# Stacked score operands copied from SBUF to SBUF instead of by way of DRAM

## Chip, cores, metric

One core of one Trainium2 chip. The metric is the time of one execution of the whole program on the device, in microseconds (us); less is better.

## What is computed

A decoder of two layers over x of 4 x 1024 x 256 with a context of 4 x 77 x 256: each layer has a mixing step, a step that looks at the context, and a feed-forward step, each with a residual and a layer norm. The change touches the first step alone, causal self-attention with 16 heads of 16 elements:

```python
qkv = x @ in_proj_w.T + in_proj_b
q, k, v = jnp.split(qkv, 3, axis=-1)          # each [4, 1024, 16, 16]
scores = jnp.einsum('bqhd,bkhd->bhqk', q, k) * d ** (-0.5)
scores = jnp.where(_mask(s)[None, None], -jnp.inf, scores)
attn = jax.nn.softmax(scores, axis=-1)
ctx = jnp.einsum('bhqk,bkhd->bqhd', attn, v).reshape(b, s, e)
return ctx @ out_proj_w.T + out_proj_b
```

## The kernel before

The program runs its stages one after another; `stage_self_attention` is the second, after the constants are loaded. It works on 4 batches of 1024 tokens, and in each batch on 4 groups of 4 heads, 16 groups G in all.

**Parts and stacks.** A float32 value of q or k is split into three bfloat16 parts (`part[0]` high, `part[1]` middle, `part[2]` low). A score is then one bfloat16 matmul whose contraction has 96 rows: six blocks of 16 rows, in which the parts of Q stand as high, high, high, middle, middle, low and those of K as high, middle, low, high, middle, high. Such an arrangement of one head is a stack, held in `Qs` and `Ks` with the rows on partitions 0 to 95, the group, the head and the token along them.

**Row blocks.** The projections come in four row blocks n of 128 rows: n = 0 and 1 are Q and K of heads 0 to 7 (groups 0 and 1), n = 2 and 3 those of heads 8 to 15 (groups 2 and 3). Each is made in two halves of 512 tokens. For each half TensorE projects (`project_qk`, L626), ScalarE writes the high part (`split_high`, L419), VectorE what is left (`split_middle`, L498), and GpSimd the middle and low parts (`split_rest`, L356 and L357), which counts `rest_split`. There is one buffer of each part for Q and one for K, so blocks 2 and 3 overwrite blocks 0 and 1.

**From parts to stacks.** All these transfers are issued by SyncE, in the order of its program. `store_parts` (L303) writes a row block's parts to a DRAM tensor `parts_d`, six transfers of 64 rows; `load_stack` (L316) waits until they are there and loads a group's stack, six transfers of 16 to 48 rows of 8 KB; a load that repeats a part reads it with a broadcast. Into a stack that an earlier batch used, it loads only when that batch's scores of the group are done (`t_done`). ScalarE writes into a part buffer only when its former content is stored (L416, L418).

**The loop.** For each group and each of 12 steps k, TensorE makes the transposed scores of 4 heads (`scores`, L719), ScalarE the exponentials (`exponent`, L453), GpSimd masks the diagonal blocks (L387), and TensorE weighs the values (`weigh`, L734). `scores` uses three PSUM banks in turn: a score waits for the exponential of the third score before it. The row maxima that the exponentials need are found ahead: `piece` (L702) makes score pieces of a later group, VectorE takes their maxima (`maxima`, L513), TensorE transposes them (L643), and ScalarE's queue copies them into three rows of `Qs` (`place_maxima`, L466). Pieces of group G+1 and G+2 are spread over the steps of G by `pieces_at`; those of a new group begin at step 8, two groups ahead, and the first waits for `stacked` of that group (L696). The projections of the next batch are spread likewise by `job_at`: row blocks 0 and 1 in steps 7 to 11 of a batch's group 1, blocks 2 and 3 in steps 5 to 10 of its group 2. Every engine works off its own list strictly in order.

**The start.** For batch 0 all jobs of `FIRST_JOBS` come ahead of the loop: the turning of x, blocks 0 and 1, the values, blocks 2 and 3. TensorE then makes the pieces of group 0; VectorE has the four halves of blocks 2 and 3 in its list ahead of the first maxima. GpSimd fills the constant rows of `Ks` (L378) and of `V` (L380, L381) after the last split, and TensorE waits for these before the first scores.

Of the kernel before, what the change touches and what calls it, by code (L numbers as in the profile page):

```python
# [8 lines left out]
BF16 = mybir.dt.bfloat16  # L9
# [7 lines left out]
B, S, D = 4, 1024, 256  # L17
# [11 lines left out]
HD0 = D // H0  # L29
GH = 4  # L30
NG = H0 // GH
# [76 lines left out]
NP, NS, GROUPS = len(PIECES), len(PV_STEPS), B * NG  # L108
# [118 lines left out]
def stage_self_attention(nc, env, A):  # L227

    with ExitStack() as ctx:
        sem = ctx.enter_context(semaphores(nc))  # L230
        sb = lambda n, s, d=F32: ctx.enter_context(nc.sbuf_tensor(n, s, d))
        Qs = sb("Qs", [P, NG, GH, S], BF16)
        Ks = sb("Ks", [P, NG, GH, S], BF16)
        V = sb("V", [P, 2, TB, H0, 32])
        PT = sb("PT", [P, 3, GH, 512])
        part = [sb(f"part{k}", [P, 2, S], BF16) for k in range(3)]
# [13 lines left out]
        shift = sb("shift", [P, TB])  # L250
        banks = env.banks
        psO = banks[:, 6, :]
        parts_d = env.parts_d

        x_loaded = env.x_loaded
        ones_set = sem("a_ones_set")
# [2 lines left out]
        dve_kept = sem("a_dve_kept")  # L259
        high_split = sem("a_high_split")  # L260
        rest_split = sem("a_rest_split")
        parts_out = [sem(f"a_parts_out{n}") for n in range(4)]
        stacked = [sem(f"a_stacked{g}") for g in range(NG)]
        s_done = sem("a_s_done")
        s_maxed = sem("a_s_maxed")
# [14 lines left out]

        ORDER = (0, 2, 1, 3)

        HM_RUNS = ((0, 0, 0, 1, 3), (0, 3, 1, 1, 2), (1, 3, 0, 2, 1), (1, 5, 0, 1, 1))
        L_RUNS = ((0, 5, 2, 1, 1), (1, 0, 0, 3, 1))

        def scores_at(G, k, h):

# [6 lines left out]
        with nc.Block() as block:  # L294
            @block.sync
            def _(sp):
                def store_parts(b, n):

                    sp.wait_ge(rest_split, 8 * b + 2 * n + 2)
                    for kind in range(3):  # L300
                        for half in range(2):
                            g = 2 * (n // 2) + half
                            sp.dma_start(parts_d[b:b + 1, g, n % 2, kind].rearrange("o d h n -> (o h) d n"),  # L303
                                         part[kind][64 * half:64 * half + 64, n % 2, :]).then_inc(parts_out[n], 16)

                def load_stack(b, g):

                    for n in (2 * (g // 2), 2 * (g // 2) + 1):
                        sp.wait_ge(parts_out[n], 96 * (b + 1))
                    if b > 0:  # L310
                        sp.wait_ge(t_done, GH * NS * (NG * (b - 1) + g + 1))
                    for qk_no, place, kind, n, times in HM_RUNS + L_RUNS:
                        src = parts_d[b:b + 1, g, qk_no, kind:kind + n].rearrange("o k d h n -> o (k d) (h n)")
                        if times > 1:
                            src = src.broadcast_to((times, n * HD0, GH * S))
                        sp.dma_start((Qs, Ks)[qk_no][HD0 * place:HD0 * (place + n * times), g, :, :], src).then_inc(stacked[g], 16)  # L316

                store_parts(0, 0)
                store_parts(0, 1)
                load_stack(0, 0)  # L320
                load_stack(0, 1)
                store_parts(0, 2)
                store_parts(0, 3)
                load_stack(0, 2)
                load_stack(0, 3)
                for b in range(B):
                    if b > 0:
                        load_stack(b, 3)
                    if b < B - 1:
                        store_parts(b + 1, 0)  # L330
                        store_parts(b + 1, 1)
                        load_stack(b + 1, 0)
                        load_stack(b + 1, 1)
                    if b < B - 1:
                        store_parts(b + 1, 2)
                        store_parts(b + 1, 3)
                        load_stack(b + 1, 2)
                sp.wait_ge(nm_loaded, 48 * GROUPS)

            @block.gpsimd  # L340
# [63 lines left out]
            @block.scalar  # L404
            def _(act):
                def keep_x(b, c, half):

                    act.wait_ge(job_done, JOB_NO[("x", b, c, half)] + 1)
                    act.activation(xT[:, c, half * 512:half * 512 + 512], banks[:, job_bank(("x", b, c, half)), :], ACT.Copy).then_inc(act_kept, 1)

                def split_high(b, n, half):

                    m = ORDER[n]
                    act.wait_ge(job_done, JOB_NO[("qk", b, n, half)] + 1)
                    if half == 0 and n >= 2:
                        act.wait_ge(parts_out[n - 2], 96 * (b + 1))  # L416
                    if half == 0 and n < 2 and b > 0:
                        act.wait_ge(parts_out[n + 2], 96 * b)  # L418
                    act.activation(part[0][:, n % 2, 512 * half:512 * half + 512], banks[:, job_bank(("qk", b, n, half)), :],  # L419
                                   ACT.Identity, bias=env.b_in[:, m:m + 1]).then_inc(high_split, 1)  # L420

                def keep_v(b, i):

                    act.wait_ge(job_done, JOB_NO[("v", b, i)] + 1)
                    act.activation(V[:, b % 2, 2 * i:2 * i + 2, :, 0:HD0], banks[:, job_bank(("v", b, i)), :].rearrange(
                        "p (t h d) -> p t h d", t=2, d=HD0), ACT.Copy).then_inc(act_kept, 1)

                def keep_at(b, c, half):

                    act.wait_ge(job_done, JOB_NO[("at", b, c, half)] + 1)  # L430
                    act.activation(aT[:, c, half * 512:half * 512 + 512], banks[:, job_bank(("at", b, c, half)), :],
                                   ACT.Identity, bias=env.b_in[:, 4 + c:5 + c]).then_inc(act_kept, 1)

                def keep(job):

                    if job and job[0] == "x":
                        keep_x(*job[1:])
                    if job and job[0] == "qk":
                        split_high(*job[1:])
                    if job and job[0] == "v":  # L440
                        keep_v(*job[1:])
                    if job and job[0] == "at":
                        keep_at(*job[1:])

                def exponent(G, k, h):

                    c, j = PV_STEPS[k]
                    n = 512 * (c + 1) - max(512 * c, P * j)
                    K = NS * G + k
                    act.wait_ge(t_done, GH * K + h + 1)  # L450
                    if h == 0 and K >= 3:
                        act.wait_ge(pv_done, K - 2)
                    act.activation(PT[:, K % 3, h, 0:n], scores_at(G, k, h)[:, 0:n], ACT.Exp, scale=HD0 ** -0.5).then_inc(exp_done, 1)  # L453

                def normal(b, t):

                    if t == 0:
                        act.wait_ge(rstd_done, b + 1)
                    act.activation(env.X[:, TB * b + t, :], env.X[:, TB * b + t, :], ACT.Identity, scale=rstd[:, t:t + 1],
                                   bias=shift[:, t:t + 1]).then_inc(x_done, 1)  # L460

                def place_maxima(G):

                    act.wait_ge(dve_kept, kept_by_dve(JOB_NO[("maxima", G)] + 1))
                    for s in range(3):
                        act.dma_start(Qs[ROWS + s:ROWS + s + 1, G % NG, :, :].rearrange("o h (t q) -> o (h t) q", q=P),  # L466
                                      nmT[GH * TB * s:GH * TB * (s + 1), :]).then_inc(nm_loaded, 16)

                for job in FIRST_JOBS:
                    keep(job)  # L470
                place_maxima(0)
                for G in range(GROUPS):
                    for k in range(NS):
                        if k == 9 and G < GROUPS - 1:
                            place_maxima(G + 1)
                        for h in range(GH):
                            exponent(G, k, h)
                            if h == 2:
                                keep(job_at(G, k))
                        if G % NG == 1 and G > NG and k >= 4:  # L480
                            normal(G // NG - 1, k - 4)
                for job in LAST_JOBS:
                    keep(job)
                for t in range(TB):
                    normal(B - 1, t)
# [126 lines left out]
            def _(pe):  # L612
# [79 lines left out]
                def piece(G, i):  # L692

                    t, heads, k0, k1, stride = PIECES[i]
                    if i == 0:
                        pe.wait_ge(stacked[G % NG], 96 * (G // NG + 1))  # L696
                    if NP * G + i >= 3:
                        pe.wait_ge(s_maxed, NP * G + i - 2)
                    o = piece_at(G, i)
# [1923 lines left out]
def decoder(nc, A, out):  # L2623
    env = Env()
    with ExitStack() as ctx:
# [6 lines left out]
        env.amax = sb("amax", [P, NT])  # L2632
        with ExitStack() as c1:
            sb1 = lambda n, s, d=F32: c1.enter_context(nc.sbuf_tensor(n, s, d))
            env.parts_d = nc.dram_tensor("parts_d", [B, NG, 2, 3, HD0, GH, S], BF16, kind="Internal").ap()
            env.ps = env.banks[:, 0:4, :].rearrange("p a n -> p (a n)")
            sem1 = c1.enter_context(semaphores(nc, "in_"))
            env.x_loaded = [sem1(f"x_loaded{b}") for b in range(B)]
# [51 lines left out]
```

## Time and profile before

| | us |
|---|---|
| median of 3 runs | 2623.63 (2623.6 to 2623.95) |
| profiled execution | 2627.24 |
| its span, first to last instruction | 2625.5 |
| busy in the span: TensorE | 1916.4 |
| VectorE | 1755.6 |
| ScalarE | 1062.3 |
| GpSimd | 691.1 |

The hardware profiler records one execution. A span's idle time is put down to the event that ended it, so a wait names the engine or the transfer that came last. In the rows PE is TensorE's matmuls, DVE VectorE, ACT ScalarE, POOL GpSimd, SP SyncE; SPq and ACTq are their queues, whose transfers' issue is shown, not their travel. L702 is line 702 of the kernel. The granted clock is TensorE's, as a share of 2.4 GHz. DMA is the mean busy share of the 16 DMA engines.

### The profile page before, as it was taken

What the parts mean: (1) busy time and instruction counts of PE and PEld (TensorE: products, weight loads), DVE (VectorE), ACT (ScalarE), POOL (GpSimd) and SP (SyncE); (2) the same over time, 40 slices, a digit from 0 to 9 for tenths busy, and PEclk for the clock granted to TensorE, in tenths of its full rate; (3) what the DMA queues carried; (4) which work ended last, traced back from release to release, by engine and by line L of the source; (5) the groups of instructions that cost most, each with busy time, mean ns of one, the idle gap of its engine ahead of it and who ended that gap; (6) DMA issues with size and microseconds to landing.
All of it is one profiled execution on the core that took longest, in us unless ns stands there. A gap on an engine that the chain in (4) does not pass through costs nothing. (4 is left out here: it accounts for less than half of the span.)

```text
span 2625.5 us, 32407 instructions
## 1 busy us (share of the span) xinstructions
PE 1916.4 (73%) x8952; PEld 1099.9 (42%) x8952; DVE 1755.6 (67%) x4001; ACT 1062.3 (40%) x2993; POOL 691.1 (26%) x992
## 2 busy tenths in 40 slices
PE   4798989989955999994987679688710101788887
PEld 2343444534343666663432237444300001555554
DVE  1776758768422777775469687566558883887886
ACT  1265656656722555552366221011232421333332
POOL 4122131221100111110024105222334000555554
PEclk8799999999987999996999789899765555898998
DMA  5304132041014000001000000000030001000000
GB/s 138 87 31 93 27 78 70 25 95 29 2 69 154 1 1 0 0 0 36 0 0 0 0 0 0 16 0 0 8 69 0 1 1 19 7 10 10 12 10 16
DMA packets 55677, 73.29 MB, mean 28 GB/s; under 512 B 19591, under 2 KB 44408, under 8 KB 52244
## 3 DMA queue, kind: packets, MB, share of 16 engines
q1 hardware_dynamic: 47652, 70.72, 10.1%
q10 hardware_dynamic: 7920, 1.29, 0.4%
q8 instruction: 50, 0.82, 0.1%
q14 instruction: 55, 0.45, 0.1%
HBM read 47.89 MB, written 23.72 MB: 27 GB/s over the span
## 5 line engine op out<-in xcount | busy, mean ns | idle before, releaser
L513 DVE TENSOR_REDUCE nm<-banks 128x1 f32<-128x512 f32 (+3 forms) x608 | 370.0, 657 | 180.7 <-PE banks L706 154.6
L453 ACT ACTIVATE PT<-banks 128x512 f32<-128x512 f32 (+3 forms) x768 | 345.5, 493 | 240.4 <-PE banks L719 232.0
L1463 PE MATMUL banks<-XT,wguT 128*128 x576 | 257.4, 607 | 59.5 <-ACTq L1607 25.5
L702 PE MATMUL banks<-Ks,Qs 96*128 96x512 bf16 (+3 forms) x768 | 238.0, 341 | 65.8 <-DMA Ks<-parts_d 54.0
L719 PE MATMUL banks<-Qs,Ks 99*128 99x512 bf16 (+3 forms) x768 | 251.8, 334 | 15.4 <-ACT PT L453 10.1
L1463 PEld LDWEIGHTS banks<-XT,wguT 128*128 128x128 f32 x576 | 111.0, 195 | 205.5 <-issue 188.3
L1136 ACT ACTIVATE Pr<-banks,nmx 128x77 f32<-128x77 f32 x512 | 158.9, 329 | 90.1 <-DVE nmx L1010 87.3
L387 POOL TENSOR_SCALAR_AFFINE_SELECT PT<-PT 128x512 f32<-128x512 f32 x128 | 81.2, 635 | 423.5 <-ACT PT L453 423.5
L2371 PE MATMUL banks<-wguT,h_xqT 128*128 128x352 f32 x512 | 167.5, 482 | 0.4 <-ACT h_xqT L2450 0.3
L734 PE MATMUL banks<-PT,V 128*32 128x512 f32 (+3 forms) x1536 | 165.6, 503 | 0.1
L1185 PE MATMUL banks<-G,xnT 128*128 (+2 forms) x384 | 151.8, 519 | 0.9 <-ACT xnT L1145 0.9
L719 PEld LDWEIGHTS banks<-Qs,Ks 99*128 99x128 bf16 x768 | 74.0, 99 | 179.9 <-ACT PT L453 120.9
L1217 PE MATMUL banks<-VW,PrT 128*128 (+3 forms) x640 | 144.8, 381 | 0.0
L2418 PE MATMUL banks<-wdT,h_hqT 128*128 128x256 f32 (+1 forms) x384 | 122.1, 471 | 19.3 <-ACT h_hqT L2459 17.4
L1217 PEld LDWEIGHTS banks<-VW,PrT 128*128 128x128 f32 (+1 forms) x640 | 119.1, 190 | 15.7
L2371 PEld LDWEIGHTS banks<-wguT,h_xqT 128*128 128x128 f32 x512 | 98.7, 198 | 62.4 <-issue 16.2
L702 PEld LDWEIGHTS banks<-Ks,Qs 96*128 96x128 bf16 x768 | 77.8, 101 | 111.3 <-DMA Ks<-parts_d 55.7
L2130 PE MATMUL banks<-ident,g_W 128*128 128x128 f32 (+2 forms) x36 | 9.3, 422 | 150.1 <-POOL g_W L2123 80.0
L2408 PE MATMUL banks<-ctx,path 77*128 (+1 forms) x96 | 18.6, 309 | 135.7 <-DMA path<-path_d 135.2
L1136 ACT ACTIVATION_READ_ACCUMULATOR Pr<-banks,nmx 128x1 f32 x512 | 106.9, 209 | 0.0
L2418 PEld LDWEIGHTS banks<-wdT,h_hqT 128*128 128x128 f32 (+1 forms) x384 | 83.1, 231 | 54.5 <-ACT h_hqT L2459 28.9
L706 PE MATMUL banks<-mask_qk,identb 128*128 128x128 bf16 x512 | 105.4, 230 | 0.0
(349 smaller groups left out, 3942.5 us busy)
## 6 DMA issues: line engine op xcount, KB each, us to landing
parts_d<-part SPq DMA_DIRECT2D x96, 128.0 KB
Qs<-parts_d SPq DMA_DIRECT2D x16, 384.0 KB
Ks<-parts_d SPq DMA_DIRECT2D x16, 384.0 KB
vw_d<-vws SPq DMA_DIRECT2D x32, 154.0 KB
VW<-vw_d SPq DMA_DIRECT2D x4, 1152.0 KB
X<-in_x_dram SPq DMA_DIRECT2D x4, 1024.0 KB, 11.0
Qs<-parts_d SPq DMA_DIRECT2D x16, 256.0 KB
Ks<-parts_d SPq DMA_DIRECT2D x16, 256.0 KB
```

The source lines that it names most:

```text
L453: act.activation(PT[:, K % 3, h, 0:n], scores_at(G, k, h)[:, 0:n], ACT.Exp, scale=HD0 ** -0.5).then_inc(exp_done, 1)
L513: dve.tensor_reduce(out, a, AX.X, ALU.max, negate=True).then_inc(s_maxed, 1)
L702: mm = pe.matmul(o[:, a * stride:a * stride + k1 - k0], Qs[0:ROWS, G % NG, h, t * P:(t + 1) * P], Ks[0:ROWS, G % NG, h, k0:k1], start=True ...
L706: mm = pe.matmul(o[:, e - P:e], env.identb[:], env.mask_qk[:], start=False, stop=True, skip_group_check=True)
L719: mm = pe.matmul(o[:, 0:q1 - q0], Ks[0:ROWSM, G % NG, h, j * P:(j + 1) * P], Qs[0:ROWSM, G % NG, h, q0:q1], start=True, stop=True)
L734: mm = pe.matmul(psO[32 * h:32 * h + 32, q0 - 512 * c:512], V[:, (G // NG) % 2, j, GH * (G % NG) + h, :], PT[:, K % 3, h, 0:q1 - q0], star ...
L1136: ins = act.activation(Pr[:, u, h * KV:(h + 1) * KV], psS[:, u, k, (h - h0) * KV:(h - h0 + 1) * KV], ACT.Exp, bias=nmx[:, u, h:h + 1], acc ...
L1185: mm = pe.matmul(psS[:, u, k, 0:(h1 - h0) * KV], xnT[:, u, c, :], g, start=c == 0, stop=c == CH - 1)
L1217: mm = pe.matmul(psY[:, 0:D], PrT[0:w, u, c, :], v, start=c == 0, stop=c == KC - 1)
L1463: mm = pe.matmul(ps[:, m, :], env.wguT[:, c, k, m * P:(m + 1) * P], env.XT[:, c, bass.ds(BLK * b, BLK)], start=c == 0, stop=c == CH - 1)
L2371: mm = pe.matmul(ps[:, 2 * k + half, 0:HALF], xqT[:, u, c, :], env.wguT[:, c, k, half * HALF:(half + 1) * HALF], start=c == 0, stop=c == C ...
L2418: mm = pe.matmul(ps[:, Y, 0:D], hqT[0:w, u, c, :], env.wdT[0:w, c, :], start=c == 0, stop=c == M1 - 1)
```

## The change

The DRAM tensor `parts_d`, the stores and the loads are gone. SyncE copies each 16-row block of a stack straight from the part buffer, one transfer per head and block: 24 for the Q stack of a group as soon as its Q parts are split, 24 for the K stack as soon as its K parts are. SyncE goes through the groups in order, batch by batch. The part buffers are now the sources of these copies, so ScalarE's waits ahead of `split_high` are on whole stacks: before blocks 2 and 3 on stacks 0 and 1 of the same batch, before blocks 0 and 1 of the next batch on stacks 2 and 3. `STACK` is the count that a stack's 48 transfers add to its semaphore.

```diff
@@ the order of the parts in a stack
-        HM_RUNS = ((0, 0, 0, 1, 3), (0, 3, 1, 1, 2), (1, 3, 0, 2, 1), (1, 5, 0, 1, 1))
-        L_RUNS = ((0, 5, 2, 1, 1), (1, 0, 0, 3, 1))
+        PLACES = ((0, 0, 0, 1, 1, 2), (0, 1, 2, 0, 1, 0))
+        STACK = 16 * 2 * 6 * GH
@@ SyncE
-                def store_parts(b, n):
-
-                    sp.wait_ge(rest_split, 8 * b + 2 * n + 2)
-                    for kind in range(3):
-                        for half in range(2):
-                            g = 2 * (n // 2) + half
-                            sp.dma_start(parts_d[b:b + 1, g, n % 2, kind].rearrange("o d h n -> (o h) d n"),
-                                         part[kind][64 * half:64 * half + 64, n % 2, :]).then_inc(parts_out[n], 16)
-
-                def load_stack(b, g):
-
-                    for n in (2 * (g // 2), 2 * (g // 2) + 1):
-                        sp.wait_ge(parts_out[n], 96 * (b + 1))
-                    if b > 0:
-                        sp.wait_ge(t_done, GH * NS * (NG * (b - 1) + g + 1))
-                    for qk_no, place, kind, n, times in HM_RUNS + L_RUNS:
-                        src = parts_d[b:b + 1, g, qk_no, kind:kind + n].rearrange("o k d h n -> o (k d) (h n)")
-                        if times > 1:
-                            src = src.broadcast_to((times, n * HD0, GH * S))
-                        sp.dma_start((Qs, Ks)[qk_no][HD0 * place:HD0 * (place + n * times), g, :, :], src).then_inc(stacked[g], 16)
...
+                def stack(b, g):
+
+                    for qk_no in range(2):
+                        n = 2 * (g // 2) + qk_no
+                        sp.wait_ge(rest_split, 8 * b + 2 * n + 2)
+                        if b > 0 and qk_no == 0:
+                            sp.wait_ge(t_done, GH * NS * (NG * (b - 1) + g + 1))
+                        for place, kind in enumerate(PLACES[qk_no]):
+                            for h in range(GH):
+                                row = 64 * (g % 2) + HD0 * h
+                                sp.dma_start((Qs, Ks)[qk_no][HD0 * place:HD0 * place + HD0, g, h, :],
+                                             part[kind][row:row + HD0, qk_no, :]).then_inc(stacked[g], 16)
+
+                for g in range(NG):
+                    stack(0, g)
+                for b in range(1, B):
+                    for g in range(NG):
+                        stack(b, g)
                 sp.wait_ge(nm_loaded, 48 * GROUPS)
@@ ScalarE, split_high
                     if half == 0 and n >= 2:
-                        act.wait_ge(parts_out[n - 2], 96 * (b + 1))
+                        act.wait_ge(stacked[0], STACK * (b + 1))
+                        act.wait_ge(stacked[1], STACK * (b + 1))
                     if half == 0 and n < 2 and b > 0:
-                        act.wait_ge(parts_out[n + 2], 96 * b)
+                        act.wait_ge(stacked[2], STACK * b)
+                        act.wait_ge(stacked[3], STACK * b)
@@ TensorE, piece
                     if i == 0:
-                        pe.wait_ge(stacked[G % NG], 96 * (G // NG + 1))
+                        pe.wait_ge(stacked[G % NG], STACK * (G // NG + 1))
```

## Rows read from the trace of the kernel before

**Rows 1.** Stage table: stretch, length, busy us (instructions) per engine, clock, DMA share, GB/s.
```profile
100.00:742.00 642.00, 582.17 (x4079) 275.02 (x4079) 439.87 (x860) 395.13 (x864) 145.60 (x195) 0.97 0.21 51
```

**Rows 2.** Waits of TensorE to 740 us: waiter, awaited; total us, times, longest.
```profile
PE banks L702 <- DMA Ks<-parts_d: 54.0, 4, 29.1
```

**Rows 3.** Timeline of TensorE: start, us, line, operation [idle before <- its cause].
```profile
71.80 0.29 PE L702 MATMUL banks<-Ks,Qs 96*128 96x128 bf16 x1 [29.05 <-DMA Ks<-parts_d]
...
100.39 0.59 PE L719 MATMUL banks<-Qs,Ks 99*128 99x512 bf16 x1 [4.03 <-DMA Qs<-nmT]
...
218.04 0.29 PE L702 MATMUL banks<-Ks,Qs 96*128 96x128 bf16 x1 [9.19 <-DMA Ks<-parts_d]
...
382.59 0.29 PE L702 MATMUL banks<-Ks,Qs 96*128 96x128 bf16 x1 [7.84 <-DMA Ks<-parts_d]
...
547.29 0.29 PE L702 MATMUL banks<-Ks,Qs 96*128 96x128 bf16 x1 [7.95 <-DMA Ks<-parts_d]
```

**Rows 4.** Timeline of SyncE's issues: start, us that the issues took, line, transfers.
```profile
29.06 9.88 SPq L303 DMA_DIRECT2D parts_d<-part  x12
...
48.35 1.48 SPq L316 DMA_DIRECT2D Qs<-parts_d  x2
...
173.36 11.71 SPq L303 DMA_DIRECT2D parts_d<-part  x12
...
339.26 12.12 SPq L303 DMA_DIRECT2D parts_d<-part  x12
...
503.87 12.13 SPq L303 DMA_DIRECT2D parts_d<-part  x12
```

**Rows 5.** Stretches of a store and a load tail, columns as in rows 1.
```profile
38.00:46.00 8.00, 4.74 (x12) 1.76 (x10) 1.41 (x2) 1.27 (x2) 3.47 (x4) 1.00 0.26 102
216.00:232.00 16.00, 13.96 (x85) 6.57 (x86) 7.55 (x13) 6.93 (x16) 4.12 (x6) 0.81 0.21 80
```

**Rows 6.** SyncE's issue costs, by tile or line (min/median/max ns), then timeline.
```profile
L316 SPq DMA_DIRECT2D Ks<-parts_d x48: 407/418/1736, 49.9 to 597.4; - x48
...
L836 SPq DMA_DIRECT2D vw_d<-bo x4: 244/250/253, 758.5 to 759.4; - x4
...
L2614 SPq DMA_DIRECT2D out_dram<-vt_xo x32: 332/332/382, 2268.1 to 2622.7; - x32
...
758.50 1.12 SPq L836 DMA_DIRECT2D vw_d<-bo  x4
...
1682.64 7.40 SPq L1731 DMA_DIRECT2D r_lam<-in_L_attn_decay_dram  x16
```

**Rows 7.** Tile nmT: ns per issue on ScalarE's queue, and issue to landing.
```profile
L466 ACTq DMA_DIRECT2D Qs<-nmT x48: 510/609/1397, 96.7 to 691.2; - x48
...
DMA to landing us min/median/max: 1.8/2.2/6.7
```

**Rows 8.** Timeline of ScalarE around the row blocks' splits.
```profile
48.35 1.27 ACT L419 ACTIVATE part<-banks,b_in 128x512 bf16<-128x512 f32 x2 [6.43 <-DMA parts_d<-part]
...
177.85 0.27 ACT L453 ACTIVATE PT<-banks 128x128 f32<-128x128 f32 x1
...
199.25 0.69 ACT L419 ACTIVATE part<-banks,b_in 128x512 bf16<-128x512 f32 x1 [1.12 <-PE banks L626]
...
219.54 0.60 ACT L453 ACTIVATE PT<-banks 128x512 f32<-128x512 f32 x1 [10.06 <-PE banks L719]
...
365.15 0.69 ACT L419 ACTIVATE part<-banks,b_in 128x512 bf16<-128x512 f32 x1 [1.12 <-PE banks L626]
...
529.75 0.69 ACT L419 ACTIVATE part<-banks,b_in 128x512 bf16<-128x512 f32 x1 [1.12 <-PE banks L626]
```

**Rows 9.** Timelines of VectorE and then GpSimd at the start.
```profile
49.07 1.41 DVE L498 SCALAR_TENSOR_TENSOR rest<-banks,b_in,part 128x512 f32<-128x512 f32 x2 [6.29 <-ACT part L419]
...
72.87 21.94 DVE L513 TENSOR_REDUCE nm<-banks 128x4 f32<-128x512 f32 x38 [22.39 <-PE banks L706]
...
52.37 1.15 POOL L357 TENSOR_TENSOR part<-rest,part 128x512 bf16<-128x512 f32 x1
53.58 13.75 POOL L378 MEMSET Ks<- 32x16384 bf16 x1
...
69.02 0.31 POOL L381 MEMSET V<- 128x128 f32 x1
```

More of the change, by code:

```diff
@@ L252, in stage_self_attention @@
         psO = banks[:, 6, :]
-        parts_d = env.parts_d
         x_loaded = env.x_loaded
@@ L261, in stage_self_attention @@
         rest_split = sem("a_rest_split")
-        parts_out = [sem(f"a_parts_out{n}") for n in range(4)]
         stacked = [sem(f"a_stacked{g}") for g in range(NG)]
@@ L318, in _ @@
[L318 to L337, printed above, removed]
+                def stack(b, g):
[9 more added lines that the diff above has]
+                                             part[kind][row:row + HD0, qk_no, :]).then_inc(stacked[g], 16)
@@ L2634, in decoder @@
             sb1 = lambda n, s, d=F32: c1.enter_context(nc.sbuf_tensor(n, s, d))
-            env.parts_d = nc.dram_tensor("parts_d", [B, NG, 2, 3, HD0, GH, S], BF16, kind="Internal").ap()
             env.ps = env.banks[:, 0:4, :].rearrange("p a n -> p (a n)")
```

## The prediction

> **What bounds the kernel now.** Only the self-attention stage is touched, so I read the stage table first: from 100 to 742 us TensorE is busy 582.17 of 642 us, in lockstep with ScalarE and VectorE [rows 1]. Next the waits of TensorE. The one that concerns this change is the wait of the score pieces (L702) for a group's stacked operands: 54.0 us in four waits [rows 2]. In order of time they are 29.05 us at the start and 9.19, 7.84 and 7.95 us, one in each of batches 0 to 2, when the next batch's group 0 is first needed [rows 3]. Whatever the change does, it cannot win more than this 54.0 us.
>
> Then SyncE (SP), which issues all these transfers: it begins to store parts 29.06 us into the span and can begin to load only at 48.35; the later batches' stores begin at 173.36, 339.26 and 503.87 [rows 4]. Here the store and its round trip, about 19 us, stand ahead of every load. The transfers themselves are not fast: 102 GB/s while parts are stored, 80 GB/s at the tail of a stack load, with a quarter of the DMA engines busy [rows 5].
>
> **What the change removes.** The 96 stores and their landings go, so SP starts filling stacks as soon as the first row block's parts are split (29.06 us in the first batch) instead of 19 us later. The wait of ScalarE for stored parts (L416, L418) goes as well.
>
> **What it adds.** A stack took 6 loads; now it takes 2 x 6 x 4 = 48 transfers of 16 rows x 2 KB, 32 KB each, all issued by SP, one after another. The price of an issue decides everything. The nearest rows: 16-row loads of the same stack, median 418 ns each; 16 small loads in a row, 7.40 us, so 0.46 us from one to the next [rows 6]. I take 0.46 us, because these too are plain copies of at most 48 rows queued back to back on SP. Below stands the shortest run of issues, 4 in 1.12 us or 0.28 us each, single-row copies, and 0.33 us for an output store issued alone [rows 6]. Above stands the only copy from SBUF to SBUF in the trace, the maxima on ScalarE's queue: 609 ns median [rows 7], with a gap between two some 0.64 us. So the pitch p lies between 0.28 and 0.64 us. Can the movers keep the pace? 32 KB at the 80 to 102 GB/s of [rows 5] take 0.41 to 0.32 us, less than 0.46, so issue sets the pace. The last transfer lands 2.2 us after its issue, the median of the maxima's copies [rows 7].
>
> One stack therefore takes 48 x 0.46 = 22 us of SP, and two stacks issued back to back are complete 95p + 2.2 = 45.9 us after the first begins.
>
> **What it moves.** This is the step that counts. Before, the part buffers were free again as soon as they were stored. Now the parts of row blocks 2 and 3 may overwrite those of 0 and 1 only when stacks 0 and 1 have landed entirely: ScalarE's split_high waits for 96 transfers. It waits in ScalarE's own queue, and behind it stand the exponentials (L453). TensorE's scores() needs the exponentials of three scores back, so it stops two or three matmuls later; VectorE's split_middle stands in its queue ahead of the next maxima. In [rows 8] ScalarE's idle time of 10.06 us follows TensorE's 9.19 us stop within a microsecond: these engines do not run far apart. So I count the wait at its full length.
>
> *Batches 1 to 3.* SP begins at 173.36; stack 1 may be overwritten, since the last exponential of the group that used it starts at 177.85 [rows 8], before SP comes to it. Both stacks are complete at 173.36 + 45.9 = 219.3. ScalarE comes to row block 2 at 199.25 [rows 8], so it waits 20.0 us. Stack 0 alone is complete about 22 us earlier, at 197.2, before TensorE asks for it at 208.9, so the old wait of 9.19 us disappears. Net +10.9 us. The other two in the same way: 339.26 + 45.9 - 365.15 = 20.0, less 7.84, gives +12.2; 503.87 + 45.9 - 529.75 = 20.0, less 7.95, gives +12.1.
>
> *The start.* SP begins at 29.06; stack 0 lands at about 53, so TensorE can start its pieces some 18 us sooner than at 71.80 [rows 3]. But the gain is not kept. VectorE's list of first jobs has the four halves of row blocks 2 and 3 ahead of the first maxima, and they wait for ScalarE, which waits for stacks 0 and 1: 29.06 + 45.9 = 75.0. TensorE fills its three banks and stops. From ScalarE's restart the four halves take 6.0 us: in the old trace the second half's rest is released at 52.37 + 1.15 = 53.5 after a start at 48.35, and the fourth half needs that buffer and 0.75 us more [rows 8, 9]. VectorE's 38 maxima then begin at 81.0 instead of 72.87 [rows 9]: +8.1 us. They take 21.94 us, and the first scores follow. GpSimd's filling of the constant rows of Ks (13.75 us, L378) and of V also shifts, from an end at 69.3 to about 98, still before the first scores, which move from 100.4 [rows 3] to about 108; that cover is 10 us wide, and each us beyond it would come on top.
>
> *Costed at nothing.* Stacks 2 and 3 of a batch: their SP work starts when the batch's earlier groups end, and their pieces come at least a whole group later (642 us for 16 groups [rows 1], 40 us each), against 22 us of issue. The new wait for stacks 2 and 3 before the next batch's first split falls about a group after they land. SP has no other work in this stage, and the maxima's own transfers leave from ScalarE's queue mostly outside the 46 us in which stacks move.
>
> **Sum.** 8.1 + 10.9 + 12.2 + 12.1 = +43.3 us. In general it is 4 x 95p less what four old waits and the scheduled times give back, so 380p - 131.5 us; it is nought at p = 0.346 us. The profiled execution took 2627.24 us (span 2625.5); the unprofiled median is 2623.63, 3.6 us less, and the difference is carried over to it: **2667 us**. Neighbouring pitches: 0.42 gives +28 (2652), 0.52 gives +66 (2690). Work that TensorE does ahead of a stop may give back about 1 us per batch.
>
> The Trainium skill, page "DMA: Bandwidth & Descriptors", section "Rules for kernel authors", speaks against the change: small transfers should be coalesced, since under 64 KB one pays mostly overhead, and the page's fit has a fixed cost of about 2 us per transfer. Taken as a cost of each transfer one behind the other, that would be, as an estimate, 380 x 2.1 - 131.5 = +666 us. The rows show otherwise: three copies to Qs are issued some 0.6 us apart and each lands 2.2 us after its own issue [rows 7], so the fixed part overlaps.
>
> **The rivals.**
> 1. *Copies within SBUF are dear to issue.* If the maxima's row is the right one, p = 0.64 and two stacks need 63 us: +112 us, 2735 us. For it: it is the only SBUF-to-SBUF copy here. Against: it has 32 short pieces on another engine's queue. Anything that makes the transfers themselves slower than 0.46 us has the same effect.
> 2. *Issue is cheap: faster.* At p = 0.28 two stacks are complete in 28.8 us, ScalarE waits only 2.9 us in each batch and the maxima begin at about 64 us: -25 us, 2599 us. It decides below 0.346 us. For it: the 0.25 and 0.33 us rows [rows 6]. Against: these are single-row copies or issues standing alone; of the stack loads to Ks none took under 0.407 us.
> 3. *ScalarE's wait is hidden.* If TensorE had enough queued work, only the start (+8.1) and the old waits (-25.0) would count: -17 us, 2607 us. Against: three score banks, as said.
> 4. *No overlap.* At 2.2 us per transfer: 380 x 2.2 - 131.5 = +704 us, 3328 us. The skill's rule named above is of this kind.
>
> **How the numbers follow.** Forecast (p from 0.42 to 0.52, 2652 to 2690): 0.64. Rival 1: 0.22. Rival 2: 0.06. Rival 3: 0.04. Rival 4: 0.02. A pitch near 0.346, no change: 0.02. The range 2640 to 2736 takes in the forecast, its neighbour p = 0.39 and rival 1, 0.86 in all. The chances are counted against 0.2%, some 5 us, about what a measurement of this kernel can tell from no change: faster 0.10, same 0.02, slower 0.88.
>
> **What would show it.** In the new profile: 768 SP copies with a mean near 0.42 us; no wait of TensorE for Ks beyond the first; ScalarE waiting about 20 us three times at split_high for the stack transfers; the first maxima near 81 us; the stages behind self-attention unchanged. It is wrong if the issue pitch is off, or if ScalarE's waits do not show up in TensorE's.

## The result, and the profile after

| | us |
|---|---|
| before, median of 4 runs | 2623.61 (2620.47 to 2623.95) |
| after, median of 4 runs | 2733.27 (2728.68 to 2735.41) |
| ratio after to before | 1.0427, 95% interval 1.041 to 1.0444 |
| profiled execution after, its span | 2733.46, 2731.7 |

The kernel became 109.7 us slower. A loss of 43 us was forecast, so the direction came and the size did not.

SyncE's timeline answers to [rows 4]. Columns: start, us that the issues took, line, transfers.

```profile
28.92 15.88 SPq L305 DMA_DIRECT2D Qs<-part  x24
44.84 15.11 SPq L305 DMA_DIRECT2D Ks<-part  x24
60.00 15.43 SPq L305 DMA_DIRECT2D Qs<-part  x24
75.47 15.12 SPq L305 DMA_DIRECT2D Ks<-part  x24
...
198.24 15.55 SPq L305 DMA_DIRECT2D Qs<-part  x24
...
244.16 15.12 SPq L305 DMA_DIRECT2D Ks<-part  x24
```

Each line is the Q or the K half of one stack, 24 copies in 15 to 16 us. SP begins at 28.92 us as in the old trace at 29.06, but stacks 0 and 1 are issued only by 90.6 us, 62 us later. In batch 1 the same takes from 198.24 to 259.3. From 28.92 to 60.00 there are 48 issues, 0.65 us each with one slow issue among them; from 44.84 to 60.00 there are 24, 0.632 us each.

What one issue costs (min/median/max ns) answers to [rows 6]; below it, from issue to landing, to [rows 7].

```profile
L305 SPq DMA_DIRECT2D Qs<-part x384: 507/589/1988, 28.9 to 721.2; - x192
L305 SPq DMA_DIRECT2D Ks<-part x384: 507/589/1354, 44.8 to 737.0; - x192
...
DMA to landing us min/median/max: 1.8/2.0/3.4
```

An issue takes 589 ns, and some 43 ns pass to the next. It is not the transfers that take so long: between 36 and 60 us the DMA engines are busy to a share of 0.23 and move 51 GB/s (first line; columns as in rows 1), less than in [rows 5]. They wait for SP. The second line is the whole loop and answers to [rows 1].

```profile
36.00:60.00 24.00, 6.59 (x16) 2.65 (x14) 0.00 (x0) 0.36 (x1) 0.00 (x0) 0.75 0.23 51
126.00:854.00 728.00, 586.14 (x4079) 274.79 (x4079) 438.57 (x860) 394.55 (x864) 145.84 (x195) 0.91 0.13 30
```

TensorE's busy time in the loop is what it was, 586.14 against 582.17 us, and so is that of the other engines; the stretch grew from 642 to 728 us. The granted clock of the stretch fell from 0.97 to 0.91, but by the busy time this is worth some 4 us at most; the rest is waiting.

ScalarE's waits, and then its timeline at the four places where it waited (operation [idle before <- its cause]), answer to [rows 8].

```profile
ACT part L396 <- DMA Ks<-part: 169.7, 4, 55.7
```

```profile
92.09 2.42 ACT L396 ACTIVATE part<-banks,b_in 128x512 bf16<-128x512 f32 x4 [55.73 <-DMA Ks<-part]
...
260.73 0.69 ACT L396 ACTIVATE part<-banks,b_in 128x512 bf16<-128x512 f32 x1 [37.74 <-DMA Ks<-part]
...
453.61 0.69 ACT L396 ACTIVATE part<-banks,b_in 128x512 bf16<-128x512 f32 x1 [38.21 <-DMA Ks<-part]
...
649.27 0.69 ACT L396 ACTIVATE part<-banks,b_in 128x512 bf16<-128x512 f32 x1 [38.05 <-DMA Ks<-part]
```

The idle time stands in the brackets. Before row block 2 of each batch ScalarE stands for stacks 0 and 1: 55.73 us at the start, then 37.74, 38.21 and 38.05 us. Behind it stand the exponentials, and TensorE's waits (waiter, awaited; total us, times, longest) show where that goes; compare [rows 2].

```profile
PE banks L696 <- ACT PT L430: 117.9, 20, 35.9
PE banks L679 <- DVE nm L490: 44.7, 16, 35.1
PE banks L679 <- DMA Ks<-part: 18.8, 1, 18.8
```

The old wait for Ks is down from 54.0 to 18.8 us, once; in its place TensorE waits 35.9 us at the longest for an exponential (117.9 us in 20 waits, 10.1 us before) and 35.1 us at the start for VectorE's maxima.

The start in VectorE's timeline, against [rows 9], and in TensorE's, against [rows 3]:

```profile
92.81 1.41 DVE L475 SCALAR_TENSOR_TENSOR rest<-banks,b_in,part 128x512 f32<-128x512 f32 x2 [62.49 <-ACT part L396]
...
98.03 21.84 DVE L490 TENSOR_REDUCE nm<-banks 128x4 f32<-128x512 f32 x38
```

```profile
61.38 0.29 PE L679 MATMUL banks<-Ks,Qs 96*128 96x128 bf16 x1 [18.79 <-DMA Ks<-part]
...
98.77 0.50 PE L679 MATMUL banks<-Ks,Qs 96*128 96x384 bf16 x1 [35.08 <-DVE nm L490]
...
126.05 0.59 PE L696 MATMUL banks<-Qs,Ks 99*128 99x512 bf16 x1 [3.65 <-DMA Qs<-nmT]
```

TensorE has stack 0 at 61.38 instead of 71.80, makes three pieces and stops until 98.77. VectorE's maxima, behind the splits of row blocks 2 and 3, begin at 98.03 instead of 72.87, and the first scores at 126.05 instead of 100.39.

### The profile page after: what moved, and what is told of

Its sections match the earlier page's. It is cut to its first block and busy times, and to the rows that moved or that the text cites. A ratio compares the mean times of both kernels' runs of the same rounds, so it can differ in the third digit from the quotient of the medians.

```text
span 2731.7 us, 32979 instructions
## 1 busy us (share of the span) xinstructions
PE 1915.1 (70%) x8952; PEld 1095.0 (40%) x8952; DVE 1754.8 (64%) x4001; ACT 1061.2 (39%) x2993; POOL 690.7 (25%) x992
## 5 line engine op out<-in xcount | busy, mean ns | idle before, releaser
L696 PE MATMUL banks<-Qs,Ks 99*128 99x512 bf16 (+3 forms) x768 | 252.0, 334 | 121.9 <-ACT PT L430 117.9
L475 DVE SCALAR_TENSOR_TENSOR rest<-banks,b_in,part 128x512 f32<-128x512 f32 x32 | 23.8, 746 | 188.2 <-ACT part L396 185.8
L1194 PEld LDWEIGHTS banks<-VW,PrT 128*128 128x128 f32 (+1 forms) x640 | 119.1, 190 | 15.7
L2385 PE MATMUL banks<-ctx,path 77*128 (+1 forms) x96 | 18.9, 313 | 135.7 <-DMA path<-path_d 135.2
```

The source lines that it names most:

```text
L696: mm = pe.matmul(o[:, 0:q1 - q0], Ks[0:ROWSM, G % NG, h, j * P:(j + 1) * P], Qs[0:ROWSM, G % NG, h, q0:q1], start=True, stop=True)
L1194: mm = pe.matmul(psY[:, 0:D], PrT[0:w, u, c, :], v, start=c == 0, stop=c == KC - 1)
```

## Experiments

Theory A says: SP's issue price, 0.63 us a copy, times the 96 copies that ScalarE's wait covers, is the whole loss. Rivals are that the copies burden the engines or the memory (B), that bytes or rows set the price (C), and, for the old kernel, that the way through DRAM is slow as such (D).

**The price by itself.** A small stage of its own behind self-attention of the kernel before issues plain copies in series, each form awaited before the next.

```diff
+                for i in range(16):
+                    sp.dma_start(dram_in[i], src[0:16, 0, :]).then_inc(landed[0], 16)
...
+                    sp.dma_start(dst[0:16, i, :], src[16:32, 0, :]).then_inc(landed[1], 16)
...
+                    sp.dma_start(dst[16:32, i, :], dram_in[i]).then_inc(landed[2], 16)
...
+                    sp.dma_start(dst[32:48, i, 0:128], src[16:32, 0, 0:128]).then_inc(landed[3], 16)
...
+                    sp.dma_start(dst[64:128, i, :], src[0:64, 0, :]).then_inc(landed[5], 16)
```

The five forms of the diff are L2642 (SBUF to DRAM), L2645 (within SBUF), L2648 (DRAM to SBUF), L2651 (rows of 256 B within SBUF) and L2657 (64 rows within SBUF). L2663 issues four copies as in L2645, each awaited before the next, and L2670 sixteen such copies from ScalarE's queue. The time of the whole, 2721.72 us in one run, holds the added stage and is not compared.

> The kernel before the change with a small stage of its own behind self-attention that issues plain copies in series, each form waited for before the next: 16 rows x 2 KB from SBUF to DRAM, SBUF to SBUF, DRAM to SBUF; 16 rows x 256 B, 16 x 8 KB, 64 x 2 KB and 128 x 8 KB within SBUF; 16 x 2 KB one at a time; the same from ScalarE's queue. Theory A, an issue has a price for source and destination both in SBUF, whatever the length and number of rows: about 0.59 us for every form within SBUF, 0.42 us from DRAM, 0.5 us when issued alone. Theory C, the bytes or rows set the pace: 16 rows x 256 B well under 0.59 us, 64 rows above it.

SyncE's timeline, then the price of one issue by line (min/median/max ns), then three stretches of it (the last columns are DMA share and GB/s):

```profile
746.02 7.24 SPq L2642 DMA_DIRECT2D m_dram_in<-m_src  x16
754.52 10.08 SPq L2645 DMA_DIRECT2D m_dst<-m_src  x16
766.00 7.25 SPq L2648 DMA_DIRECT2D m_dst<-m_dram_in  x16
774.73 9.99 SPq L2651 DMA_DIRECT2D m_dst<-m_src  x16
...
792.96 10.13 SPq L2657 DMA_DIRECT2D m_dst<-m_src  x16
```

```profile
L2645 SPq DMA_DIRECT2D m_dst<-m_src x16: 584/589/607, 754.5 to 764.0; - x16
L2648 SPq DMA_DIRECT2D m_dst<-m_dram_in x16: 308/420/422, 766.0 to 772.8; - x16
...
L2670 ACTq DMA_DIRECT2D m_dst<-m_src x16: 540/611/611, 825.0 to 834.5; - x16
...
L2663 SPq DMA_DIRECT2D m_dst<-m_src x4: 507/527/556, 817.3 to 823.1; - x4
```

```profile
755.00:764.00 9.00, 0.00 (x0) 0.00 (x0) 0.00 (x0) 0.00 (x0) 0.00 (x0) 0.50 0.21 47
766.00:773.00 7.00, 0.00 (x0) 0.00 (x0) 0.00 (x0) 0.00 (x0) 0.00 (x0) 0.50 0.26 62
793.00:802.00 9.00, 0.00 (x0) 0.00 (x0) 0.00 (x0) 0.00 (x0) 0.00 (x0) 0.50 0.78 178
```

Sixteen copies with DRAM at either end take 7.24 and 7.25 us, 0.45 us each; sixteen within SBUF take 10.08 us, 0.63 us each. With rows of 256 B it is 9.99 us, with four times the rows 10.13 us: so within SBUF neither the bytes nor the rows of copies up to 128 KB count, and theory C falls for them. The same issue pace moves 47 GB/s with 16 rows and 178 GB/s with 64. Awaited one by one an issue takes 527 ns, and on ScalarE's queue 611 ns. Four copies of 16 x 8 KB have a median of 590 ns, too; four of 128 x 8 KB, 1 MB each, have 990 ns, the only form that is much dearer. With an end in DRAM only 16 rows of 2 KB were tried here.

**Half as many copies in batches 1 to 3.**

```diff
-                            for h in range(GH):
+                            for h in range(GH if b == 0 else 2):
...
```

> The changed kernel, but in batches 1 to 3 only heads 0 and 1 of each group are copied into the stacks (heads 2 and 3 keep batch 0's operands, that part of the computation is left out): 24 transfers a stack instead of 48. Theory A, the number of issues sets the wait: two stacks are complete 47 x 0.63 + 2 = 32 us after the first issue, ScalarE comes 26 us after it, so its wait falls from 38 to 6 us in each of the three batches: 2733 - 96 = 2637 us. If the wait came from something else than the number of issues it stays at 38 us, 2733 us.

SyncE's timeline in batch 1, then ScalarE at row block 2 and its waits in all (total us, times, longest):

```profile
198.23 7.46 SPq L309 DMA_DIRECT2D Qs<-part  x12
...
221.74 7.54 SPq L309 DMA_DIRECT2D Ks<-part  x12
```

```profile
230.74 0.69 ACT L400 ACTIVATE part<-banks,b_in 128x512 bf16<-128x512 f32 x1 [7.74 <-DMA Ks<-part]
```

```profile
ACT part L400 <- DMA Ks<-part: 78.9, 4, 55.7
```

The time is 2637.14 us in one run, 96.1 us less than after the change (or 90 us, if one allows for the kernel before, which ran 5.8 us shorter beside this one). ScalarE's wait fell from 37.74 to 7.74 us; without the 55.7 us at the start, where nothing was left out, the three later waits come to 23.2 us instead of 114.0. The bytes were halved as well, but by the price table they do not count at this size: the number of issues sets the wait.

**The parts doubled.** Everything of the change is kept, but row blocks 2 and 3 have buffers of their own.

```diff
-        part = [sb(f"part{k}", [P, 2, S], BF16) for k in range(3)]
+        part = [sb(f"part{k}", [P, 4, S], BF16) for k in range(3)]
...
-                    if half == 0 and n >= 2:
-                        act.wait_ge(stacked[0], STACK * (b + 1))
-                        act.wait_ge(stacked[1], STACK * (b + 1))
-                    if half == 0 and n < 2 and b > 0:
-                        act.wait_ge(stacked[2], STACK * b)
-                        act.wait_ge(stacked[3], STACK * b)
+                    if half == 0 and b > 0:
+                        act.wait_ge(stacked[2 * (n // 2)], STACK * b)
+                        act.wait_ge(stacked[2 * (n // 2) + 1], STACK * b)
...
```

> The changed kernel with two buffers of each part for Q and two for K, so blocks 2 and 3 no longer overwrite what stacks 0 and 1 are copied from (for room, what is left after the high part has one buffer, in batch 0 a second one inside the attention outputs). Theory A, ScalarE's wait for whole stacks carries the loss: all of it goes. The copies stay at 0.63 us each, stack 0 lands 47 x 0.63 + 2 = 32 us after its first issue: 61 us at the start, so the maxima begin some 11 us sooner than before the change, and about 205 us in batch 1 on the old scale, ahead of the 209 at which TensorE asks, so the three old waits (25 us) go too: 2623.6 - 36 = 2588 us. Theory B, the 768 copies themselves burden the engines or the memory: near 2733 still.

VectorE at the start, and TensorE's waits for stacks:

```profile
42.03 0.75 DVE L476 SCALAR_TENSOR_TENSOR at<-banks,b_in,part 128x512 f32<-128x512 f32 x1 [0.97 <-ACT part L397]
61.22 21.94 DVE L491 TENSOR_REDUCE nm<-banks 128x4 f32<-128x512 f32 x38 [18.43 <-PE banks L684]
```

```profile
PE banks L680 <- DMA Ks<-part: 23.9, 3, 18.9
```

2584.37 us, 0.9869 of the kernel before in the same series (95% interval 0.9852 to 0.9885), and 149 us less than the change with single buffers, or 143 us if each is taken against the kernel before of its own series (2617.79 here, 2623.61 above). The 768 copies and their price are all still there, and what they cost by themselves is less than what the old path cost: the loss stands in ScalarE's wait, and theory B falls. The splits of blocks 2 and 3 are done by 43 us, the maxima begin when stack 0 is there, at 61.22, and TensorE's waits for stacks are 18.9 us at the start and 5.0 us in all the rest.

**The wait alone.** The kernel before, its way through DRAM kept, with the new wait.

```diff
-                        act.wait_ge(parts_out[n - 2], 96 * (b + 1))
+                        act.wait_ge(stacked[0], 96 * (b + 1))
+                        act.wait_ge(stacked[1], 96 * (b + 1))
...
-                        act.wait_ge(parts_out[n + 2], 96 * b)
+                        act.wait_ge(stacked[2], 96 * b)
+                        act.wait_ge(stacked[3], 96 * b)
```

> The kernel before the change, by way of DRAM, but with ScalarE's wait ahead of blocks 2 and 3 (and 0 and 1) on the whole stacks, as in the changed kernel. Theory A: stacks 0 and 1 land some 55 us after the first store; at the start the maxima begin some 15 us later, and in each of three batches ScalarE waits about 30 us where TensorE waited 8 to 9: some +75 us, about 2700 us. Theory B, the wait is harmless: 2624 us.

ScalarE's waits for stacks, then VectorE's first maxima and TensorE's first scores:

```profile
ACT part L421 <- DMA Ks<-parts_d: 142.1, 4, 48.3
```

```profile
92.01 21.85 DVE L515 TENSOR_REDUCE nm<-banks 128x4 f32<-128x512 f32 x38
...
130.23 0.59 PE L721 MATMUL banks<-Qs,Ks 99*128 99x512 bf16 x1 [13.84 <-DMA Qs<-nmT]
```

2712.02 us, 1.0352 of before (1.0335 to 1.0369): the wait alone, with every stack still loaded by way of DRAM, costs 94 us. The expectation was 75. The three later waits, 142.1 less 48.3 us, are about the 30 us each that were expected; the start is what was underestimated. The maxima begin 19 us later than before, not 15, and then TensorE waits 13.84 us for the maxima's copies into `Qs`, where it waited 4.03 [rows 3]. These copies leave ScalarE's queue at 116.67 us, while SyncE issues the loads of stacks 2 and 3 (110.98 to 119.1), and the slowest of them lands 12.1 us after its issue. If those loads held it up, which is read from the overlap in time alone, some 10 of the 94 us come from ScalarE's wait only indirectly: it moved the loads into the way of the maxima. What releases the parts, and when, is worth more than which way they travel.

**The old loads on all engines.** What were the old waits, then, of 29.05 and 8 to 9 us [rows 3]? The Trainium skill, page "DMA: Bandwidth & Descriptors", section "Why a DMA increments its semaphore by 16 and not by 1", says that such a transfer is split over as many engines, up to 16, as divide the slowest dimension of both sides. The trace agrees: the store of [rows 5], whose outermost count in DRAM is 4, keeps a share of 0.26, 4.2 of 16 engines.

```diff
-                    for qk_no, place, kind, n, times in HM_RUNS + L_RUNS:
-                        src = parts_d[b:b + 1, g, qk_no, kind:kind + n].rearrange("o k d h n -> o (k d) (h n)")
-                        if times > 1:
-                            src = src.broadcast_to((times, n * HD0, GH * S))
+                    for qk_no, place, kind in RUNS:
+                        src = parts_d[b:b + 1, g, qk_no, kind].rearrange("o d h n -> (o d) (h n)")
...
```

> The kernel before the change, still by way of DRAM, but each stack loaded by 12 plain loads of 16 rows in place of 6, of which some are broadcasts whose outermost count is 2 or 3. Theory A, the old waits of TensorE came from the broadcast loads, which keep to two or three DMA engines (share 0.21 of 16): stack 0 lands about 14 us after the first load in place of 24, so the 25 us of waits in batches 1 to 3 go and the start gains some 9 us: about 2590 us. Theory D, the round trip through DRAM itself takes the time: no change, 2618 us or a little more.

The stretch of the two stacks' loads in batch 1, and TensorE's waits for stacks:

```profile
185.00:200.00 15.00, 14.87 (x101) 6.76 (x99) 10.38 (x22) 10.20 (x19) 6.47 (x4) 1.00 1.02 131
```

```profile
PE banks L699 <- DMA Ks<-parts_d: 19.0, 1, 19.0
```

2585.19 us, 0.9872 of before (0.9856 to 0.9889). With twice the transfers, all DMA engines are busy (a share of about 1, against 0.21 in [rows 5]), and TensorE waits for a stack once, at the start. The three later waits came from the broadcast loads and not from the way through DRAM as such, and theory D falls for them; at the start 19.0 of the 29.05 us remain.

**The stores on all engines as well.**

```diff
-                            sp.dma_start(parts_d[b:b + 1, g, n % 2, kind].rearrange("o d h n -> (o h) d n"),
+                            sp.dma_start(parts_d[b:b + 1, g, n % 2, kind].rearrange("o h d n -> (o h d) n"),
...
-            env.parts_d = nc.dram_tensor("parts_d", [B, NG, 2, 3, HD0, GH, S], BF16, kind="Internal").ap()
+            env.parts_d = nc.dram_tensor("parts_d", [B, NG, 2, 3, GH, HD0, S], BF16, kind="Internal").ap()
```

> As loads16, and the parts stand in DRAM in the order head, row, token, so that a store runs over 64 rows in one piece instead of 4 x 16. Theory A: the stores, too, spread over all engines and end some 8 us sooner: maxima at the start near 54 us, about 2578 us. Theory D: no change against the kernel before, 2618 us.

The stretch of the first store, which in [rows 5] ran at 0.26 and 102 GB/s, then the first maxima and the first scores, and a stretch before those scores:

```profile
28.00:36.00 8.00, 8.00 (x34) 6.11 (x33) 0.45 (x1) 2.79 (x5) 4.40 (x5) 1.00 0.79 181
```

```profile
52.98 21.94 DVE L510 TENSOR_REDUCE nm<-banks 128x4 f32<-128x512 f32 x38 [10.76 <-PE banks L703]
...
89.37 0.58 PE L716 MATMUL banks<-Qs,Ks 99*128 99x512 bf16 x1 [12.99 <-DMA Qs<-nmT]
```

```profile
77.00:88.00 11.00, 0.00 (x0) 0.00 (x0) 0.00 (x0) 0.00 (x0) 0.00 (x0) 0.50 1.08 151
```

2576.51 us, 0.9851 of before (0.983 to 0.9872). The maxima begin 20 us sooner than before the change, though every part still goes to DRAM and back, and 10 us sooner than with the old stores (62.99). But the first scores do not follow them: they come at 89.37, against 90.08 with the old stores. The maxima's copies into `Qs` are issued from 76.67 on, while the loads of stacks 2 and 3 keep all DMA engines busy (1.08 from 77 to 88 us), and the slowest of them landed 11.3 us after its issue. That these loads held it up is read from the overlap in time; no run tries it. So the time came near the 2578 us that were expected, but not by the start from which they were reckoned: that is luck. The two intervals, 0.983 to 0.9872 here and 0.9856 to 0.9889 with the old stores, overlap, and where the rest of the 8.7 us between the medians comes from was not followed.

**Two queues at the start.** The doubled version, with 12 of the 48 copies of the first stack issued from ScalarE's queue.

```diff
+                    if job == ("qk", 0, 2, 0):
+                        act.wait_ge(rest_split, 4)
+                        for place in range(3, 6):
+                            copy_block(act, 0, 1, place, PLACES[1][place])
...
```

> The version with doubled parts, and of the 48 copies of the first batch's stack 0 the last 12 are issued from ScalarE's queue, before its splits of blocks 2 and 3. Theory A, at the start the issue of one queue sets the time: stack 0 lands 12 x 0.63 = 7.6 us sooner, near 53 us, ScalarE's splits come 7.6 us later and end near 51 us, still before: about 2584.4 - 7 = 2577 us. If both queues share one limit on issue, no gain: 2584 us.

What SyncE and ScalarE issue at the same time, ScalarE's time for its 12 issues, and the first maxima:

```profile
28.23 15.98 SPq L300 DMA_DIRECT2D Qs<-part  x24
...
35.08 8.21 ACTq L300 DMA_DIRECT2D Ks<-part  x12
```

```profile
ACT part L403 <- issue: 7.7, 1, 7.7
```

```profile
54.31 21.93 DVE L501 TENSOR_REDUCE nm<-banks 128x4 f32<-128x512 f32 x38 [4.96 <-PE banks L694]
```

2576.58 us, 0.9844 of before (0.9823 to 0.9865). Twelve issues took ScalarE 7.7 us, 0.64 us each, and the maxima begin 6.9 us sooner than with one queue, 54.31 instead of 61.22. SyncE's 24 issues took 15.98 us meanwhile, against 15.96 with one queue: the two queues issue side by side. The intervals of the two times overlap (0.9852 to 0.9885 with one queue), so it is these rows that show the gain. The Trainium skill, page "DMA: Bandwidth & Descriptors", section "Issuing engines are not separate DMA queues", says that a second queue saves only the time of the sequencer, usually small beside the transfer. Here that time set when the stack was there, and a quarter of its issues was worth 6.9 us.

## Why the prediction was wrong

**The term that was mis-sized** is the pitch p. The prediction took 0.46 us, from a series of 16 small loads from DRAM [rows 6], "because these too are plain copies of at most 48 rows queued back to back on SP", and put the copies from SBUF to SBUF at the upper end of the range, as another engine's. Measured is 0.632 us. Among plain copies of 16 rows the price goes by whether both ends lie in SBUF: 0.63 against 0.45 us in the same series on the same queue. The maxima's row of 609 ns [rows 7] was the right one, and rival 1, which used it, gave 2735 us.

Of the old path's own rows, besides, the prediction took the cheapest. What the prediction calls 16-row loads are, by the kernel, loads of 16, 32 and 48 rows into Ks. The other transfers of the same path had higher medians; the first two lines are from the kernel before, the third from the version with both stores and loads on all engines:

```profile
L303 SPq DMA_DIRECT2D parts_d<-part x96: 502/612/10800, 29.1 to 566.6; - x96
L316 SPq DMA_DIRECT2D Qs<-parts_d x48: 419/642/1706, 48.3 to 597.0; - x48
...
L302 SPq DMA_DIRECT2D parts_d<-part x96: 445/597/2079, 27.0 to 522.9; - x96
```

These are stores of 64 rows and loads of which some are broadcasts, issued while other transfers were under way. So an end in DRAM does not make every form cheap, and what makes these dearer stays open.

With p = 0.632 the prediction's own sum is 380 x 0.632 - 131.5 = +108.7 us; +109.7 was measured. That they agree to 1 us is in part luck: in the profiled executions the stage became 111.9 us longer, the unchanged stages behind it took 5.7 us less (1876.8 after, 1882.5 before), and the kernel before had medians of 2617.79 and 2619.24 us in the two later series. The other steps, one by one:

- *ScalarE's wait counts at its full length.* Waits of 37.74, 38.21 and 38.05 us less the old 9.19, 7.84 and 7.95 give 89.0, and the start 98.03 - 72.87 = 25.2: 114.2 us. The next stage begins 111.9 us later (854.86 instead of 742.98), 2.3 us less than that sum. The prediction allowed about 1 us per batch for work done ahead; whether it is that was not shown. The doubled version shows the step from the other side.
- *The old waits go.* TensorE waited for Ks once, at the start. Held.
- *The start is not kept.* Stack 0 did land before 71.80, but at 61.38 and not 53; the four halves took 98.03 - 92.09 = 5.9 us, 6.0 forecast. Held but for p.
- *The last copy lands 2.2 us after issue.* 2.0 measured.
- *GpSimd's cover of 10 us.* Its filling ends at 116.65, the scores begin at 126.05: 9.4 us. Held.

GpSimd's last filling, behind the last point, from the changed kernel's timeline:

```profile
116.34 0.31 POOL L356 MEMSET V<- 128x128 f32 x1
```

Of the rivals, cheap issue (2) and no overlap (4) fell with the price table, and a hidden wait (3) with TensorE's waits for exponentials, 117.9 us after and 10.1 before. Landings overlap, issues on one queue do not: 24 issues took 15.11 us, though each copy landed some 2.0 us after its own issue. The warning against small transfers, quoted in the prediction from the Trainium skill, page "DMA: Bandwidth & Descriptors", section "Rules for kernel authors", pointed the right way here, by the issue price and not by 2 us paid one behind the other; the page's fit, moreover, is for transfers that GpSimd issues.

**A reading that stopped halfway.** That the stack loads used a quarter of the DMA engines stood in [rows 5] and in the prediction, but was not followed to its cause; a repair of the old path by that reading gains as much (34 us) as the doubled copies (33 us). The bound of 54.0 us was not reached by any version (the best gained some 43 us).

## What to carry over

Price a transfer by the row with the same kinds of ends, not only by one with the same number of rows or the same queue, and look at all the rows of a path before taking the cheapest. When one large transfer becomes many small ones, multiply the issue price by all those that a wait covers, and then look who stands in a queue behind that wait: here some 143 us hung on when a buffer came free: giving the next block its own buffer turned a loss of 110 us into a gain of 33. Before a way through DRAM is torn out, look at how many DMA engines its transfers use. And when transfers move in time, look at the small ones that they now meet: of the maxima's copies, 2.2 us from issue to landing in the median before, the slowest took 11 to 12 us in two of the versions.

## Not expected of the hardware

In series of plain copies an issue from SP costs 0.63 us when source and destination are both in SBUF, the same for 256 B and 2 KB rows and for 16 and 64 rows, and 0.63 us from ScalarE's queue as well (10.14 us for 16 there). With one end in DRAM it costs 0.45 us for 16 rows of 2 KB, the only form of that kind in the table. Two queues pay it side by side (15.98 us for SP's 24 while ScalarE issued 12). Why an end in DRAM makes it cheaper was not tried.
